# Last of 16 feed-forward tails, and the last layer norm, by halves of the tokens

## The diff under test

The last unit's tail and the norm of the last two batch elements leave the slots, which are eight fewer, and stand in a function of their own on each engine, issued in the last slot. Each 512-token instruction of that tail becomes two of 256 tokens. Half 0 uses the banks T, Q, K and V and half 1 the four banks of the attention. Three of the four chunks of the output projection are issued around the last values. VectorE writes the shifted input from PSUM; before, GpSimd copied it from x1. The Gelu table is loaded by hand after the last Exp that comes before it. The second feed-forward half and the norms are interleaved; the last norm reads the turned tiles from PSUM, and the last element is stored in two halves.

```diff
-SLOTS = TILES * (UNITS + 4) + 1
+SLOTS = TILES * (UNITS + 2) + 1
...
+    LAST, LAST_LAYER, LAST_X = UNITS - 1, DEPTH - 1, (UNITS - 1) % 2
+    HALF = [slice(0, SEQ // 2), slice(SEQ // 2, SEQ)]
+    BANKS = ((T, Q, K, V), (S0, S0 + 1, X0, X0 + 1))
...
-        store_normed(BATCH - 1)
+        for h in TWO:
+            sp.wait_ge(S["y_sb"], TILES * (BATCH - 1) + 2 * (h + 1))
+            sp.dma_start(out[BATCH - 1, HALF[h], :].rearrange("(i p) e -> p i e", p=P), On[0][:, 2 * h:2 * h + 2, :]).then_inc(S["out_stored"], 16)
...
+        def begin_last_half(h):
+            pe.wait_ge(S["oT_sb"], CELLS - 1)
+            for c in range(CHUNKS - 1):
+                pe.matmul(ps[:, BANKS[h][0], HALF[0]], w_o[LAST_LAYER][:, c, :], oT[LAST_X][:, c, HALF[h]], start=c == 0, stop=False)
+        def last_tail():
+            at = HALF[0]
+            first, other, third, fourth = range(4)
+            for h in TWO:
+                pe.wait_ge(S["oT_sb"], CELLS)
+                pe.matmul(ps[:, BANKS[h][first], at], w_o[LAST_LAYER][:, CHUNKS - 1, :], oT[LAST_X][:, CHUNKS - 1, HALF[h]],
+                          start=False, stop=True).then_inc(S["wo_ps"], 1)
+            for h in TWO:
+                pe.wait_ge(S["h2_sb"], 2 * LAST + 2 * (h + 1))
+                pe.matmul(ps[:, BANKS[h][other], at], centre[:], h2[:, HALF[h]], start=True, stop=True).then_inc(S["hc_ps"], 1)
+            for h in TWO:
+                pe.wait_ge(S["sq2_sb"], LAST + h + 1)
+                pe.matmul(ps[:, BANKS[h][third], at], mean_w[:], sq2[:, HALF[h]], start=True, stop=True).then_inc(S["var_ps"], 1)
+            w = w1[LAST_LAYER]
+            def gates(h):
+                pe.wait_ge(S["hn_sb"], LAST + h + 1)
+                pe.wait_ge(S["x1_sb"], LAST + h + 1)
+                if h:
+                    pe.wait_ge(S["fin_sb"], BATCH - 1)
+                for bank, (o, m) in zip((fourth, first, third), HID_PARTS):
+                    pe.matmul(ps[0:m, BANKS[h][bank], at], w[:, HID + o:HID + o + m], hn[:, HALF[h]], start=True, stop=True).then_inc(S["g_ps"], 1)
+            def linear(h, c):
+                if c:
+                    pe.wait_ge(S["gl_sb"], 3 * LAST + 3 * h + c)
+                o, m = HID_PARTS[c]
+                pe.matmul(ps[0:m, BANKS[h][(other, fourth, first)[c]], at], w[:, o:o + m], hn[:, HALF[h]], start=True, stop=True).then_inc(S["a_ps"], 1)
+            def back(h):
+                pe.wait_ge(S["gl_sb"], 3 * LAST + 3 * h + 3)
+                for c, (o, m) in enumerate(HID_PARTS):
+                    pe.wait_ge(S["u_sb"], 3 * LAST + 3 * h + c + 1)
+                    last = pe.matmul(ps[:, BANKS[h][third], at], w2[LAST_LAYER][0:m, c, :], gl[0:m, c, HALF[h]], start=c == 0, stop=c == 2)
+                last.then_inc(S["w2_ps"], 1)
+            gates(0)
+            linear(0, 0)
+            gates(1)
+            linear(0, 1)
+            linear(0, 2)
+            linear(1, 0)
+            back(0)
+            linear(1, 1)
+            linear(1, 2)
+            for h in TWO:
+                if h:
+                    back(1)
+                pe.wait_ge(S["xo_sb"], LAST + h + 1)
+                for t in (2 * h, 2 * h + 1):
+                    last = pe.transpose(ps[:, BANKS[h][other], P * (t % 2):P * (t % 2) + P], xT[LAST_X][:, P * t:P * t + P], ident[:])
+                last.then_inc(S["fin_ps"], 1)
...
+            if before == CELLS - 1:
+                pe.wait_ge(S["u_sb"], 3 * LAST)
+                begin_last_half(0)
             if before is not None:
                 values_of_pair(before, g)
+            if before == CELLS - 1:
+                begin_last_half(1)
...
+        def last_tail():
+            at, f = HALF[0], BATCH - 2
+            for h in TWO:
+                act.wait_ge(S["hc_ps"], LAST + h + 1)
+                act.activation(sq2[:, HALF[h]], ps[:, BANKS[h][1], at], ACT.Square).then_inc(S["sq2_sb"], 1)
+            for h in TWO:
+                act.wait_ge(S["var_ps"], LAST + h + 1)
+                act.activation(rs[:, HALF[h]], ps[:, BANKS[h][2], at], ACT.Ln, bias=cols[:, 2:3]).then_inc(S["lnv_sb"], 1)
+                act.wait_ge(S["lnv_sb"], LAST + h + 1)
+                act.activation(rs[:, HALF[h]], rs[:, HALF[h]], ACT.Exp, scale=-0.5).then_inc(S["rs_sb"], 1)
+            act.wait_ge(S["mv_sb"], TILES * (f + 1))
+            act.wait_ge(S["y_sb"], TILES * f)
+            act.activation(lnf[:], mv[:, :, 1], ACT.Ln, bias=cols[:, 2:3]).then_inc(S["lnf_sb"], 1)
+            act.wait_ge(S["lnf_sb"], f + 1)
+            act.activation(rf[:], lnf[:], ACT.Exp, scale=-0.5).then_inc(S["rf_sb"], 1)
+            nc.scalar.preload_act_table_set("gelu_and_others")
+            for h in TWO:
+                for c, (bank, (_, m)) in enumerate(zip((3, 0, 2), HID_PARTS)):
+                    act.wait_ge(S["g_ps"], 3 * LAST + 3 * h + c + 1)
+                    act.activation(gl[0:m, c, HALF[h]], ps[0:m, BANKS[h][bank], at], ACT.Gelu, bias=gate_b[LAST_LAYER][0:m, 1, c:c + 1]).then_inc(S["gl_sb"], 1)
+            nc.scalar.preload_act_table_set("natural_log_exp_and_others")
+            for h in TWO:
+                two = slice(2 * h, 2 * h + 2)
+                act.wait_ge(S["mv_sb"], TILES * (BATCH - 1) + 2 * (h + 1))
+                act.activation(lnf[:, two], mv[:, two, 1], ACT.Ln, bias=cols[:, 2:3]).then_inc(S["lnf_sb"], 1)
+                act.wait_ge(S["lnf_sb"], BATCH - 1 + h + 1)
+                act.activation(rf[:, two], lnf[:, two], ACT.Exp, scale=-0.5).then_inc(S["rf_sb"], 1)
 
...
+        def statistics(done, y, tiles=range(TILES)):
+            for t in tiles:
+                dve.bn_stats(st[:, t, :], y(t)).then_inc(S["st_sb"], 1)
+            dve.wait_ge(S["st_sb"], done)
+            for t in tiles:
+                dve.bn_aggr(mv[:, t, :], st[:, t, :]).then_inc(S["mv_sb"], 1)
+        def last_tail():
+            at, f = HALF[0], BATCH - 2
+            x = xT[LAST_X]
+            dve.wait_ge(S[f"x_in{LAST_X}"], 16 * (LAST // 2 + 1))
+            dve.wait_ge(S["hc_ps"], LAST)
+            dve.wait_ge(S["xo_sb"], LAST)
+            for h in TWO:
+                o, n = HALF[h].start, (SEQ // 2, SEQ // 2 - 1)[h]
+                dve.wait_ge(S["wo_ps"], LAST + h + 1)
+                dve.tensor_tensor(h2[0:64, HALF[h]], ps[0:64, BANKS[h][0], at], x[0:64, HALF[h]], ALU.add).then_inc(S["h2_sb"], 1)
+                dve.tensor_tensor(h2[64:P, o + 1:o + 1 + n], ps[64:P, BANKS[h][0], 0:n], x[64:P, o:o + n], ALU.add).then_inc(S["h2_sb"], 1)
+            for h in TWO:
+                dve.tensor_tensor(x1[:, HALF[h]], ps[:, BANKS[h][0], at], x[:, HALF[h]], ALU.add).then_inc(S["x1_sb"], 1)
+            dve.wait_ge(S["fin_sb"], f + 1)
+            dve.wait_ge(S["y_sb"], TILES * f)
+            statistics(TILES * (f + 1), lambda t: y[:, t, :])
+            for h in TWO:
+                dve.wait_ge(S["rs_sb"], LAST + h + 1)
+                dve.scalar_tensor_tensor(hn[:, HALF[h]], ps[:, BANKS[h][1], at], vec[LAST_LAYER][:, 0:1], rs[:, HALF[h]],
+                                         ALU.mult, ALU.mult).then_inc(S["hn_sb"], 1)
+            dve.wait_ge(S["rf_sb"], f + 1)
+            for t in range(TILES):
+                dve.tensor_scalar(y[:, t, :], y[:, t, :], mv[:, t, 0:1], rf[:, t:t + 1], ALU.subtract, ALU.mult).then_inc(S["y_sb"], 1)
+            def gated(h, c):
+                m = HID_PARTS[c][1]
+                dve.wait_ge(S["gl_sb"], 3 * LAST + 3 * h + c + 1)
+                dve.wait_ge(S["a_ps"], 3 * LAST + 3 * h + c + 1)
+                dve.scalar_tensor_tensor(gl[0:m, c, HALF[h]], ps[0:m, BANKS[h][(1, 3, 0)[c]], at], gate_b[LAST_LAYER][0:m, 0, c:c + 1], gl[0:m, c, HALF[h]],
+                                         ALU.add, ALU.mult).then_inc(S["u_sb"], 1)
+            def finish(h):
+                dve.wait_ge(S["w2_ps"], LAST + h + 1)
+                dve.wait_ge(S["xa_sb"], BATCH - 1 + h + 1)
+                dve.scalar_tensor_tensor(x[:, HALF[h]], ps[:, BANKS[h][2], at], vec[LAST_LAYER][:, 2:3], x1[:, HALF[h]],
+                                         ALU.add, ALU.add).then_inc(S["xo_sb"], 1)
+            def norm(h):
+                two = (2 * h, 2 * h + 1)
+                turned = lambda t: ps[:, BANKS[h][1], P * (t % 2):P * (t % 2) + P]
+                dve.wait_ge(S["fin_ps"], BATCH - 1 + h + 1)
+                dve.wait_ge(S["y_sb"], TILES * (BATCH - 1))
+                statistics(TILES * (BATCH - 1) + 2 * (h + 1), turned, two)
+            def divide(h):
+                dve.wait_ge(S["rf_sb"], BATCH - 1 + h + 1)
+                for t in (2 * h, 2 * h + 1):
+                    dve.tensor_scalar(On[0][:, t, :], ps[:, BANKS[h][1], P * (t % 2):P * (t % 2) + P], mv[:, t, 0:1], rf[:, t:t + 1],
+                                      ALU.subtract, ALU.mult).then_inc(S["y_sb"], 1)
+            for c in range(3):
+                gated(0, c)
+            gated(1, 0)
+            finish(0)
+            gated(1, 1)
+            gated(1, 2)
+            norm(0)
```

(20 more changed lines are left out.)

## The computation

```python
x = L0_attn_x                                  # (8, 512, 128) f32
x = layernorm(x + soft_rope_attention(x))      # first stage
x = layernorm(x + local_layers(x))             # second stage: two layers of
def _layer(x, ...):
    h = shift_token(x)                         # the upper 64 features come from the token before
    q, k, v = split(h @ wqkv)                  # 8 heads of 64; l2norm, scales, rotary
    x = x + local_attention(q, k, v) @ wo      # windows of 64 tokens and the window before
    h = shift_token(x)
    h = (h - mean(h)) / sqrt(var(h) + 1e-5) * lg + lb
    a, g = split(h @ w1 + b1)                  # each 341 wide
    return x + (a * gelu(g)) @ w2 + b2
```

## Where the time went without the edit

| | |
|---|---|
| time, median of 3 (us) | 1308.98 (1308.05 to 1311.96) |
| the profiled execution's own time (us) | 1309.31 |
| its span in the profile (us) | 1307.5 |
| mean granted TensorE clock | 0.966 |
| TensorE matmul busy | 1175.9 us (90%) |
| VectorE busy | 912.6 us (70%) |
| ScalarE busy | 677.1 us (52%) |
| GpSimd busy | 565.6 us (43%) |

### Profiler output for the unedited kernel

One profiled execution on the slowest core, in us unless ns is written; L12 is line 12 of the kernel. 1 busy time (PEld: TensorE's weight loads), 2 busy tenths in 40 slices (PEclk: granted clock), 3 DMA queues, 4 the chain that ended last, 5 costly groups with the idle time before them and its releaser, 6 DMA issues. The chain is left out here.

```text
span 1307.5 us, 37711 instructions
## 1 busy us (share of the span) xinstructions
PE 1175.9 (90%) x15917; PEld 621.7 (48%) x15917; DVE 912.6 (70%) x1486; ACT 677.1 (52%) x1067; POOL 565.6 (43%) x645
## 2 busy tenths in 40 slices
PE   5467999999999989868999999999999999999985
PEld 3223333333433333225666656665666666666651
DVE  7898797978876666537676667667766777677432
ACT  3325756666665455524355455545554456445542
POOL 5055446273743320435434544454445444544200
PEclk8687999999999999989899999999999999999998
DMA  2532426152433532005101220122012102210200
GB/s 62 119 96 38 107 50 143 38 123 66 92 87 66 128 126 41 5 12 128 47 11 47 54 55 11 46 55 55 19 47 62 47 26 55 58 43 19 55 26 16
DMA packets 61058, 77.73 MB, mean 59 GB/s; under 512 B 9138, under 2 KB 46812, under 8 KB 59868
## 3 DMA queue, kind: packets, MB, share of 16 engines
q1 hardware_dynamic: 60892, 75.33, 23.7%
HBM read 40.21 MB, written 19.92 MB: 46 GB/s over the span
## 5 line engine op out<-in xcount | busy, mean ns | idle before, releaser
L1672 POOL TENSOR_TENSOR b_W<-b_W,b_rot 128x512 f32<-128x512 f32 x128 | 160.5, 1276 | 281.7 <-DVE b_rot L1574 281.7
L743 ACT ACTIVATE a_E<-ps 128x768 f32<-128x768 f32 (+1 forms) x192 | 168.8, 879 | 139.7 <-PE ps L420 137.1
L598 DVE TENSOR_REDUCE a_mN<-ps 128x2 f32<-128x256 f32 (+3 forms) x256 | 202.6, 818 | 52.0 <-PE ps L394 51.6
L1216 PE MATMUL ps<-b_w_qkv,b_hT 128*128 128x512 f32 x384 | 188.5, 622 | 6.8 <-DVE b_v L1526 4.7
L434 PE MATMUL ps<-a_E,a_v 128*36 128x512 f32 (+3 forms) x1024 | 178.8, 448 | 15.9 <-DVE a_Ot L618 8.2
L1573 DVE TENSOR_TENSOR b_W<-ps,b_tab 128x512 f32<-128x512 f32 x128 | 87.8, 686 | 112.8 <-ACT b_sq L1408 112.8
L1398 ACT ACTIVATE b_E<-ps 128x512 f32<-128x512 f32 x128 | 69.5, 595 | 157.0 <-PE ps L1184 156.9
L1627 POOL TENSOR_TENSOR b_W<-b_W,b_rn 128x512 f32<-128x512 f32 x128 | 130.0, 1043 | 1.9
L1216 PEld LDWEIGHTS ps<-b_w_qkv,b_hT 128*128 128x128 f32 x384 | 67.9, 192 | 75.6 <-issue 67.9
L388 PE MATMUL ps<-a_k,a_q 48*64 48x128 bf16 (+3 forms) x1024 | 79.3, 310 | 26.7 <-DMA a_k<-split_rows 17.2
L434 PEld LDWEIGHTS ps<-a_E,a_v 128*36 128x36 f32 x1024 | 45.6, 112 | 115.2 <-issue 63.0
(11 more groups left out here) (205 smaller groups left out, 2573.6 us busy)
## 6 DMA issues: line engine op xcount, KB each, us to landing
a_Pq<-kept_probs SPq DMA_DIRECT2D x128, 72.0 KB
b_v_even<-b_v SPq DMA_DIRECT2D x16, 520.0 KB, 5.2
b_v_even<-b_v SPq DMA_DIRECT2D x16, 390.0 KB, 6.3
split_rows<-a_s SPq DMA_DIRECT2D x16, 384.0 KB, 2.6
a_q<-split_rows SPq DMA_DIRECT2D x32, 192.0 KB, 4.8
a_k<-split_rows SPq DMA_DIRECT2D x32, 192.0 KB, 5.5
split_rows<-a_s SPq DMA_DIRECT2D x16, 256.0 KB, 2.2
b_xT<-xs SPq DMA_DIRECT2D x16, 256.0 KB, 2.9
```

The costliest lines, as they stand in the source:

```text
L598: dve.tensor_reduce(mN[G_ % 2][:, i, 2 * pp:2 * pp + 2], ps[:, first:first + 2, off:off + P * i + P], AX_X, ALU.max).then_inc(S["max_sb"], 1)
L743: act.activation(E[g % 2][:, :, CHUNK_OFF[c]:CHUNK_OFF[c] + n], ps[:, S0:S0 + 2, 0:n], ACT.Exp, scale=SCALE_A).then_inc(S["E_sb"], 1)
L1216: pe.matmul(ps[:, bank, :], hT[u % 2][:, P * i:P * i + P], w_qkv[u // BATCH][:, INNER * part:INNER * part + INNER], start=True, stop=True) ...
L1672: pool.tensor_tensor(w, w, r, ALU.add).then_inc(S["add_sb"], 1)
```

## On the chip

Faster: a run takes 0.99% less time than it did.

| | before | after |
|---|---|---|
| time, median (us) | 1308.51 (4 runs, 1305.18 to 1311.96) | 1296.42 (4 runs, 1294.86 to 1296.84) |
| ratio to the kernel before | | 0.9901, 95% interval 0.9879 to 0.9923 |
| span of the profiled execution (us) | 1307.5 | 1293.1 |
| mean granted TensorE clock | 0.966 | 0.975 |

The account below looks back on a forecast made before the run. Latency was taken to bound the last 31 us, the only part changed. Savings along its chain summed to 9.5 us, less 0.5 for the clock: 9.0 us, or 1300.0 us, range 1297.0 to 1303.6.

Parts of the forecast that it names:

- the shift, to the centring: Last tail: two half adds on VectorE replace x1 and both GpSimd copies, 2.1 us in all; saving 1.3 us.
- centring to hn: Last tail, from the centring to hn: 4.4 us before, going by halves saves 1.5 us.
- hn to the first Gelu: Last tail, 3.6 us before: saves 1.0 us because the 1.28 us table load now lies beside other work.
- first Gelu to the last transposes: Last tail, 9.4 us before: saves 2.5 us; matmul work is the same, three gating steps still alternate with it.
- last norm: Norm at the end of the tail, 4.35 us without its copy to y: saves 1.9 us.
- Latency bounds the stretch: Last 31 us: no engine is full, one instruction at a time runs, so what is cut from the chain comes off the time.
- Halving an instruction leaves 0.6 of its latency: Last tail: halving a 512-token instruction cuts its latency to about 0.6, an estimate; the other half fills gaps.
- Three half chunks of the output projection put ahead of the last values: Output projection: one chunk instead of four behind the last values, three half chunks (1.3 us) ahead; net saving 1.3 us.
- Gelu's table load lies beside hn and the gate product: Between hn and first Gelu: the 1.28 us load lies beside hn and first gate matmuls, not fully hidden; saving 1.0 us.
- The store's tail stays at 3.9 us: End of the kernel, from the store at 1303.57 to the span's 1307.5: 3.9 us, no saving.
- I take off 0.5 for the clock: Whole tail: 0.5 us deducted from the summed 9.5 us for the clock, leaving 9.0 us.
- The strongest way to slower: Tail: thinner matmuls hold the clock at half, some 11 us of matmuls double, time 1311; slower given 0.02.

## Review

### Why the prediction was close in its chain and wrong in its clock

The main cause of the measured gain is that the last stretch of the kernel, from the last feed-forward product of the last unit but one to the end, is shorter: 25.3 us in each of two traces of the changed kernel, where the kernel before took 34.5 us in one trace and 36.8 in another. The gain of 9.2 to 11.5 us has three parts. With small products filling TensorE's waits, so that its granted clock stayed at 1.00, the old tail took 33.9 us, and the changed tail left undivided, with 512-token instructions, took 29.7 (one trace of each). So 4.2 us come from what the change does besides halving: four banks, the new order, the shift on VectorE, the norm out of PSUM and the early load of Gelu's table. 4.4 us come from the halving (29.7 to 25.3). The remaining 0.6 to 2.9 us (34.5 or 36.8 less 33.9) are the clock. The four parts of the 4.2 us other than the table were not tried one by one.

The forecast was a saving of 9.0 us: 9.5 along the chain of waits, less 0.5 for the clock. Its terms, against the first pair of traces:

| step | before | after | saved | forecast |
|---|---|---|---|---|
| last product of the unit before, to the first sum | 6.72 | 5.87 | 0.85 | 1.3 |
| the shift, to the centring | 2.08 | 0.94 | 1.14 | 1.3 |
| centring to hn | 4.36 | 3.03 | 1.33 | 1.5 |
| hn to the first Gelu | 3.64 | 2.51 | 1.13 | 1.0 |
| first Gelu to the last transposes | 9.42 | 6.87 | 2.55 | 2.5 |
| last norm | 4.35 | 2.6 | 1.75 | 1.9 |
| store to the end | 3.9 | 3.5 | 0.4 | 0 |
| sum | 34.5 | 25.3 | 9.2 | 9.5 |

That the sum of this pair, 9.2, is so near to the forecast 9.0 is luck: at a full clock the chain gave 8.6 us (33.9 - 25.3) where 9.5 were forecast, and the clock gave 0.6 where a loss of 0.5 was. The measured 12.1 us hold more than the stretch: 5.2 us of the two traces' difference lie ahead of it, where the kernels do not differ.

- Latency bounds the stretch, one instruction waiting for another: right for the old tail. In the changed one TensorE works almost without a gap from 1278.2 to 1286.4 us, so for 8.3 of the 25.3 us its own work is the limit. Halving an instruction leaves 0.6 of its latency: right. An f32 add on VectorE took 0.69 us for 512 columns and 0.42 for 256, the centring on TensorE 1.12 and 0.70. The Trainium skill (VectorE: DVE Perf Modes, "The TRN2 errata — SBUF-src ops pay a fixed extra latency per instruction") gives (N+151)/0.96 ns for an f32 tensor_tensor add, which is 691 ns for 512 columns and, as an estimate, 424 for 256. The traces agree, although one operand of these adds lies in PSUM.
- Three half chunks of the output projection put ahead of the last values, net gain 1.3 us: 0.85 measured. The other half's three chunks, put behind the values, ended at 1271.7 us, 0.5 after VectorE was done with the attention output that TensorE turns next.
- Gelu's table load lies beside hn and the gate product, most of 1.0 us, not fully hidden because other work comes first on ScalarE: the size came out (1.13), the reason did not. In the changed kernel the load begins at 1278.84 us, and the first gate product had ended at about 1278.76, because the second half's Ln and Exp and the other element's norm come first on ScalarE. With the load put behind the wait for the gate product, the last stretch took 25.3 us all the same. What shortens this step is hn (0.76 to 0.48 us) and the first gate product (1.46 to about 0.6, an undivided one on a falling clock against half of one at the full clock). The reason holds in the undivided tail: with the clock at 1.00 this step took 3.31 us in the old tail and 1.96 in the undivided changed one, where the load of 1.28 us ended 0.3 us before Gelu began.
- The store's tail stays at 3.9 us: it was 0.4 shorter, as only half of the element is left to be stored when the last tile is ready (128 KB landing in 1.8 us, 256 KB in 2.3).
- "I take off 0.5 for the clock": this is the step that failed. The window with a granted clock of 0.62 was read as a risk that thinner products would make worse, and as a cost of the changed kernel. It was a cost of the old tail, which the changed one is rid of. In the changed kernel the clock is 1.00 as long as TensorE has work. In the kernel before it fell to 0.50, the lower of its two levels (1.2 GHz), from 1287.6 us in one execution and from 1278.6 in another, after waits of some 2 us between single products, and in the second the centring took 2.03 us instead of 1.14. The term should have been a gain of 0.6 to 2.9 us, on top of what the chain gives at a full clock, in place of a loss of 0.5. Filled waits kept the clock at 1.00 in the old tail and in the undivided one; without them it fell in three traces of three. So TensorE's waiting lets it fall; at which of the waits it does so differs between executions. The Trainium skill (TensorE: Matmul & The Clock Gate, "Part 1: The HAM clock gate") says that a monitor gates the array's clock between 1.2 and 2.4 GHz by how busy the array has been; these runs agree.
- The strongest way to slower, thin products holding the clock at half: the opposite happened. In the changed tail the halves follow each other more closely: TensorE's longest wait from the centring on is 0.8 us, where the old tail has waits of 2.1 and 2.2 us.
- The range, down to 1297.0 us, took what lies ahead of the tail as fixed, and this too failed. The product that ends where the last stretch begins started between 1265.0 and 1272.0 us in eight traces, of kernels whose work up to there is the same: at 1270.2, 1267.0 and 1267.4 with the old tail, 1265.0, 1267.1 and 1269.2 with the changed one, 1271.6 and 1272.0 with the undivided one. Two traces of the undivided tail can't tell whether its late start is more than chance. These starts go with the clock: between 540 and 640 us the granted clock was 0.93 in the trace with the earliest, 0.91 in the four that follow and 0.88 in the three latest, and from 140 to 540 and from 640 to 1260 us it was 1.00 in all eight. What decides it in each execution was not tried. The first four times of the changed kernel had a median of 1296.42 us, 0.6 below the range; five more had 1298.85, inside it and 9.9 us below the kernel before. All nine together have 1297.02, at the range's edge, and the kernel before 1308.8. So that the time fell outside the range is in part chance; that the gain is larger than forecast is in part the clock.

### What to carry to other kernels

A tail in which each engine waits for another cost twice here: by the waits, and by a TensorE clock that falls behind them. So read the granted clock of such a stretch in more than one execution, and count a restructuring that closes TensorE's waits as keeping the clock, not as endangering it. Splitting a chain in two halves with banks of their own leaves about 0.6 of each latency on the path and fills the rest with the other half, until one engine is full; here banks, order and the early table load gave as much as the halving. A load issued earlier in the program hides only what the engine's own queue ahead of it and the length of the product beside it let it hide: 1.3 us beside an undivided product, nothing beside a halved one.

### What the runs showed of the hardware

- The same instructions in the same program had the clock at 1.00 until 1287.6 us in one execution and at half from 1278.6 in another, where they also ran 3.3 us earlier. In the second a single wait of 2.1 us, after 4.5 us in which TensorE was busy, stood ahead of the fall; the same wait behind the same work stands in the first, without a fall.
- Eighteen bf16 products of 256 columns took 2.13 us in a wait of 2.3, and delayed the product behind them by nothing visible (the centring, which waited for GpSimd, began 0.15 us after the last of them ended); the clock stayed at 1.00.
- A switch of ScalarE's table cost 1.28 us, and where the next activation waited for nothing else, it started 0.01 to 0.02 us after it.
